# A macaron block (feed-forward, attention, feed-forward) on one core: reciprocal roots by one GpSimd instruction, new orders between the first feed-forward and attention, heads added by GpSimd, another order of the stack transfers

### Which function is being tuned?

```python
x = L0_attn_x                                   # (8, 256, 256), 2048 tokens
x = x + 0.5 * ffn(layernorm(x), router_w, gate_w, up_w, down_w)
x = x + attn(layernorm(x), Wq, bq, Wk, bk, Wv, bv)
x = x + 0.5 * ffn(layernorm(x), router_w, gate_w, up_w, down_w)

def ffn(h, ...):                                # 8 experts, I = 512, top 1
    route = sigmoid(h @ router_w); e = argmax(route)
    return (silu(h @ gate_w[e]) * (h @ up_w[e])) @ down_w[e] * max(route)

def attn(h, ...):                               # causal, 16 heads of 16, 4 key/value groups
    q, k, v = h @ Wq + bq, h @ Wk + bk, h @ Wv + bv
    return softmax(mask(q @ k.T / 4)) @ v
```

### Which lines change?

- The guess and the Newton steps go. VectorE makes only variance + eps, and GpSimd forms the root by one `tensor_tensor` with `ALU.pow` against a tensor of -0.5 (`ln_root`, `round_root`).
- The second load's groups are 1, 1, 2 and 1 batches instead of 1, 3 and 1; batches 0 to 2 are applied by VectorE and batch 3 by GpSimd.
- TensorE's list in the transition: 14 warming matmuls, no longer after the first statistics; more of them between the steps; batch 2 is projected, and batch 3 transposed, ahead of the maxima, where before they lay between them.
- The keys of batches 0 and 1 are cast by VectorE; counts of queries and keys are separate (`a_kh`, `a_kr`, `a_km`, `a_kl`), and landings are counted by two semaphores in turn.
- All key transfers of the first three batches are issued by SyncE, part by part between those of the queries. The first batch's row of maxima is issued by ScalarE. In the loop SyncE issues keys high and middle, the row, the queries, and the key's low part last.
- `a_heads_add` moves to GpSimd for all but the last batch, ahead of the masks of its step; `at` has two buffers; the bank is free when the division is done (`a_hd`).
- In the loop the key's bias moves behind the first reduction, the copy of the maxima behind the third, and TensorE's transposes of values and maxima behind `a_values`.

```diff
-        LN_GROUPS = (((0, BA), (BA, B)), ((0, 1), (1, 4), (4, 5)))
+        LN_GROUPS = (((0, BA), (BA, B)), ((0, 1), (1, 2), (2, 4), (4, 5)))
...
+        def ln_root(k, i):
+            t0, t1 = tiles(k, i)
+            nc.gpsimd.wait_ge(s_st[k], i + 1)
+            nc.gpsimd.tensor_tensor(rsf[:, t0:t1], ve[:, t0:t1], root[:, t0:t1], ALU.pow).then_inc(s_rs[k], 1)
...
             for j in range(XG):
                 gather(l, j)
+                if l == 0 and j == 1:
+                    ln_root(0, 1)
+            if l == 1:
+                round_root(FINAL)
...
         def a_heads_div(n, seen):
             nc.vector.wait_ge(dve, seen[0])
+            if n >= 2:
+                nc.vector.wait_ge(a_x3, n - 1)
...
-        def a_heads_add(n, seen):
+        def a_heads_add(n, eng=nc.gpsimd):
             b, g = divmod(n, NG)
-            nc.vector.wait_ge(dve, seen[0])
+            eng.wait_ge(a_hd, n + 1)
+            if eng is nc.vector:
+                eng.wait_ge(a_x3, n)
...
         @block.sync
         def _(sp):
...
-            a_stack_q(sp, 0)
-            a_stack_k(sp, 0, (2,))
-            for part in range(3):
-                a_stack_q(sp, 1, (part,))
-                a_stack_k(sp, 1, (part,))
-            for part in range(2):
-                a_stack_q(sp, 2, (part,))
-                a_stack_k(sp, 2, (part,))
-            a_max_row(sp, 0)
-            a_stack_q(sp, 2, (2,))
-            a_stack_k(sp, 2, (2,))
+            for b in range(QB):
+                for part in range(3):
+                    a_stack_q(sp, b, (part,))
+                    a_stack_k(sp, b, (part,))
             for b in range(B):
                 if b + 1 < B:
                     a_max_row(sp, b + 1)
                 if b + 3 < B:
-                    a_stack_k(sp, b + 3)
+                    a_stack_k(sp, b + 3, (0, 1))
                     a_stack_q(sp, b + 3)
+                    a_stack_k(sp, b + 3, (2,))
         @block.gpsimd
         def _(p):
...
-            ln_newton(1, 1, seen)
-            ln_apply(2, p)
-            a_split_dve2(1, p)
-            a_split_dve3(1, p)
-            a_split_dve2(2, p)
-            a_split_dve3(2, p)
-            ln_newton(1, 2, seen)
+            ln_root(1, 0)
+            ln_root(1, 1)
+            ln_root(1, 2)
+            ln_root(1, 3)
+            ln_apply(3, p)
+            a_q_rest(2, p)
+            a_k_rest(2, p)
+            a_q_low(2, p)
+            a_k_low(2, p)
             a_mask(0)
             for n in range(NG * B):
+                if 2 <= n < NG * (B - 1) + 2:
+                    a_heads_add(n - 2)
                 if n + 1 < NG * B:
                     a_mask(n + 1)
         @block.scalar
         def _(a):
...
             for b in range(3):
-                ln_evacuate(1, b, PRO_T[b])
+                if b != 1:
+                    ln_evacuate(1, b, PRO_T[b])
                 a_split_act(b, PRO_Q[b])
+                a_q_high(b)
                 a_vt_act(b, PRO_KV[b])
-                a_split_act2(b)
-                a_split_act3(b)
+                if b == 2:
+                    a_k_high(b)
+                a_q_mid(b)
+                if b == 2:
+                    a_k_mid(b)
                 if b == 0:
-                    a_stack_k(a, 0, (0, 1))
+                    ln_evacuate(1, 1, PRO_T[1])
             ln_evacuate(1, 3, PRO_T[3])
+            a_max_row(a, 0)
...
         @block.vector
         def _(v):
...
+            for b in range(2):
+                a_split_k(b, PRO_KV[b])
+                a_k_high(b, v)
+                a_q_rest(b)
+                a_k_rest(b)
+                a_k_mid(b, v)
+                a_q_low(b)
+                a_k_low(b)
+                a_split_v(b, PRO_KV[b])
+                if b == 0:
+                    ln_apply(2)
+            a_split_k(2, PRO_KV[2])
+            a_split_v(2, PRO_KV[2])
...
             for n in range(NG * B):
-                if g == 1 and prep:
-                    a_split_k(b + 3)
                 if n >= 2:
                     a_heads_sum(n - 2, seen)
                 if more:
                     a_max_dve(m, 0)
+                if g == 1 and prep:
+                    a_split_k(b + 3)
                 if n >= 2:
                     a_heads_div(n - 2, seen)
...
-                if n >= 2:
-                    a_heads_add(n - 2, seen)
+                if n - 2 >= NG * (B - 1):
+                    a_heads_add(n - 2, v)
                 if more:
                     a_max_dve(m, 1)
...
                 if more:
                     a_max_dve(m, 2)
+                if g == 1 and b + 1 < B:
+                    a_neg_copy(b + 1)
         @block.tensor
         def _(pe):
...
-            pe.wait_ge(s_st[1], 1)
             warm()
             ln_transpose(1, 0, PRO_T[0])
+            warm(2)
             a_proj_q(0, PRO_Q[0])
             a_proj_kv(0, PRO_KV[0])
             ln_transpose(1, 1, PRO_T[1])
+            warm(3)
             a_vt_pe(0, PRO_KV[0])
+            warm(3)
             a_proj_q(1, PRO_Q[1])
             a_proj_kv(1, PRO_KV[1])
+            ln_transpose(1, 2, PRO_T[2])
+            warm(2)
             a_vt_pe(1, PRO_KV[1])
+            warm(2)
...
+            a_proj_q(2, PRO_Q[2])
+            a_proj_kv(2, PRO_KV[2])
+            a_vt_pe(2, PRO_KV[2])
+            pe.wait_ge(s_xs[1], 3)
+            ln_transpose(1, 3, PRO_T[3])
+            pe.wait_ge(s_one, 16 * (1 + QB))
             for m in range(NG + 3):
                 for u in range(3):
                     a_max_pe(m, u)
-                    if 2 <= m <= NG + 1:
+                    if m < NG + 2:
                         warm(1, bank[0])
```

More of the change, by code:

```diff
@@ L53 @@
 EARLY = 3
-WARM = 10
+WARM = 14
 WARM_FRONT = 8
@@ L309, in macaron @@
         s_one = sem("s_one")
-        s_row = [sem(f"s_row{r}") for r in range(QB)]
+        s_root = sem("s_root")
         dve = sem("dve")
-        pool = sem("pool")
         s_st = [sem(f"s_st{k}") for k in range(3)]
@@ L361, in macaron @@
         a_ql = sem("a_ql")
-        a_qs = [sem(f"a_qs{i}") for i in range(QB)]
-        a_ks = [sem(f"a_ks{i}") for i in range(KB)]
+        a_kh = sem("a_kh")
+        a_kr = sem("a_kr")
+        a_km = sem("a_km")
+        a_kl = sem("a_kl")
+        a_qs = [sem(f"a_qs{i}") for i in range(2)]
+        a_ks = [sem(f"a_ks{i}") for i in range(2)]
         a_a = sem("a_a")
@@ new lines, in a_q_mid, with a_q_low, cast, a_k_high @@
+        def a_q_mid(b, a=nc.scalar):
+            a.wait_ge(a_qr, b + 1)
+            a.copy(qp[:, b % 2, 1], qr[:]).then_inc(a_qm, 1)
+        def a_q_low(b, v=nc.vector):
+            v.wait_ge(a_qm, b + 1)
+            v.tensor_tensor(qp[:, b % 2, 2], qr[:], qp[:, b % 2, 1], ALU.subtract).then_inc(a_ql, 1)
+        def cast(eng, dst, src):
+            return eng.copy(dst, src) if eng is nc.scalar else eng.tensor_copy(dst, src)
+        def a_k_high(b, a=nc.scalar):
+            k_landed(a, b)
+            a.wait_ge(a_k32, b + 1)
+            cast(a, kp[:, b % 2, 0], k32).then_inc(a_kh, 1)
@@ new lines, in a_k_rest, with a_k_mid, a_k_low @@
+        def a_k_rest(b, v=nc.vector):
+            v.wait_ge(a_kh, b + 1)
+            if b >= 1:
+                v.wait_ge(a_kl, b)
+            v.tensor_tensor(kr[:], k32, kp[:, b % 2, 0], ALU.subtract).then_inc(a_kr, 1)
+        def a_k_mid(b, a=nc.scalar):
+            a.wait_ge(a_kr, b + 1)
+            cast(a, kp[:, b % 2, 1], kr[:]).then_inc(a_km, 1)
+        def a_k_low(b, v=nc.vector):
+            v.wait_ge(a_km, b + 1)
+            v.tensor_tensor(kp[:, b % 2, 2], kr[:], kp[:, b % 2, 1], ALU.subtract).then_inc(a_kl, 1)
@@ L1690, in _ @@
             normalise(0, 0)
-            ln_newton(0, 1, seen, v)
             normalise(0, 1)
@@ L1753, in _ @@
                     a_max_dve(m, 2)
-                if g == 2 and b < B - 2:
-                    round_half(b, seen)
+                if g == 1 and b + 1 < B:
+                    a_neg_copy(b + 1)
                 if g == 0 and b + 1 < B:
@@ L1759, in _ @@
                     round_stats_next(b, seen)
-                if g == 2 and b < B - 2:
-                    round_guess(b, seen)
                 if n == LATE:
@@ L1776, in _ @@
                 a_heads_div(n, seen)
-                a_heads_add(n, seen)
+                a_heads_add(n, v)
             ffn_dve(1, seen)
@@ L1867, in _ @@
                     a_scores(n + 1, 2)
+                a_values(n)
+                if g == 1 and b + 3 < B:
+                    a_vt_pe(b + 3)
+                if m < NG * B:
+                    a_max_pe(m, 2)
                 if g == 1:
```

280 lines of the change are left out of this document (90 added, 190 removed).

### Where does the old version spend its time?

The page is one execution under the profiler, slowest core; times in us unless marked ns, Lnnn a source line. Parts: engine busy times, 40 slices in busy tenths (PEclk is TensorE's granted clock), DMA queues, the critical chain, the costliest instruction groups (busy, mean ns, idle before and its releaser), DMA issues.

```text
span 422.3 us, 8291 instructions
## 1 busy us (share of the span) xinstructions
PE 362.7 (86%) x3083; PEld 287.4 (68%) x3083; DVE 246.1 (58%) x734; ACT 142.5 (34%) x296; POOL 170.7 (40%) x286
## 2 busy tenths in 40 slices
PE   8999999999991667697979898788789997999990
PEld 6759899999770444365655565455479997999670
DVE  5788953222223627687869696789975883222220
ACT  3121111111110333476656576458534110111110
POOL 1061115554111513466657672637670112564111
PEclk9699999999996869999899899999999999999996
DMA  8939831289305777206152343600040001289200
GB/s 278 392 103 404 300 138 62 70 300 289 126 16 176 167 82 118 59 9 88 43 80 68 55 90 41 114 26 30 25 120 17 16 26 51 62 293 348 91 14 22
DMA packets 27225, 50.73 MB, mean 120 GB/s; under 512 B 4512, under 2 KB 20772, under 8 KB 26021
## 3 DMA queue, kind: packets, MB, share of 16 engines
q1 hardware_dynamic: 19530, 26.07, 24.0%
q0 software_dynamic: 4512, 21.50, 15.0%
q10 hardware_dynamic: 3136, 2.54, 2.2%
HBM read 35.87 MB, written 6.55 MB: 100 GB/s over the span
## 4 chain that ended last, share of the span: by engine, by line
PE 60%; DVE 12%; DMA 10%; SPq 6%; issue 4%; POOL 3%; ACT 3%; ACTq 1%; POOLq 0%; DVEq 0%
PE bank L1014 25%; PE bank L1040 13%; DMA area<-area 6%; SPq L1331 4%; PE bank L1228 2%; PE bank L830 2%; PE bank L976 2%; PE bank L604 2%; PE bank L1004 2%; PE bank L568 2%; PE bank L1448 1%; SPq L1344 1%; DVE mxa L1403 1%; POOL area L1464 1%; DVE area L1525 1%
## 5 line engine op out<-in xcount | busy, mean ns | idle before, releaser
L1014 PEld LDWEIGHTS bank<-area,W 128*128 128x128 f32 x1024 | 118.9, 192 | 1.3
L1014 PE MATMUL bank<-area,W 128*128 128x128 f32 x1024 | 119.7, 275 | 0.0
L1455 ACT ACTIVATE area<-bank 128x512 f32<-128x512 f32 x96 | 53.2, 598 | 31.5 <-PE bank L1448 31.3
L1177 DVE TENSOR_TENSOR area<-area,bank 128x512 f32<-128x512 f32 x34 | 23.4, 687 | 68.0 <-issue 47.6
L1040 PE MATMUL bank<-W,area 128*128 128x256 f32 x256 | 60.9, 381 | 0.7 <-DVE area L1162 0.7
L1464 POOL TENSOR_SCALAR_AFFINE_SELECT area<-area 128x512 f32<-128x512 f32 x64 | 40.9, 654 | 48.1 <-ACT area L1455 47.8
L1113 ACT ACTIVATE area<-bank 128x512 f32<-128x512 f32 x34 | 20.3, 597 | 97.7 <-PE bank L1014 91.1
L1040 PEld LDWEIGHTS bank<-W,area 128*128 128x128 f32 x256 | 46.1, 190 | 6.7 <-issue 1.8
L1407 DVE TENSOR_REDUCE mxa<-bank 128x2 f32<-128x512 f32 x64 | 42.7, 681 | 1.7 <-PE bank L1392 1.6
L907 POOL DMA_INDIRECT out<-area,sidx x17 | 17.0, 1000 | 63.0 <-DVE area L1162 61.5
L907 POOL DMA_INDIRECT x2d<-area,sidx x17 | 17.0, 1001 | 60.7 <-DVE area L1162 60.7
(11 more groups left out here) (196 smaller groups left out, 563.5 us busy)
## 6 DMA issues: line engine op xcount, KB each, us to landing
W<-wall SPq DMA_DIRECT2D x24, 512.0 KB, 7.3
area<-area SPq DMA_DIRECT2D x48, 128.0 KB
area<-x SPq DMA_DIRECT2D x8, 256.0 KB, 4.9
area<-x2d SPq DMA_DIRECT2D x8, 256.0 KB, 4.4
rows<-area ACTq DMA_DIRECT2D x8, 256.0 KB, 2.3
area<-JV SPq DMA_DIRECT2D x43, 32.0 KB, 2.0
area<-rowsq SPq DMA_DIRECT2D x3, 256.0 KB, 8.8
area<-x,gidx POOLq DMA_INDIRECT x18, 2.8
```

Source lines behind the costliest of these rows:

```text
L1014: last = pe.matmul(ps[:, i * P:(i + 1) * P], W[:, w:w + P], xT[:, j % 2, c, :], start=(c == 0), stop=(c == C - 1))
L1177: v.tensor_tensor(out, sil[:, n % 2, :], bank[2 + n % 2][:], ALU.mult).then_inc(f_h[l], 1)
L1455: a.activation(PT[:, n % 2, u * 512:(u + 1) * 512], bank[u][:], ACT.Exp, scale=D ** -0.5).then_inc(a_e, 1)
```

### What were the times without the change?

| | us |
|---|---|
| median of 3 runs (426.46 to 430.88) | 429.25 |
| the profiled execution, its own time | 424.01 |
| its span, first to last instruction | 422.3 |
| busy: PE / DVE / ACT / POOL | 362.7 / 246.1 / 142.5 / 170.7 |
| chain that ended last: PE / DVE / DMA / SP's queue | 60% / 12% / 10% / 6% |
| first tile's gate matmuls, first feed-forward | from 28.86 |
| second load of the tokens issued | from 130.75 |
| first scores of the loop | 175.85 |
| first tile's gate matmuls, second feed-forward | from 311.09 |

### What did the forecast say?

It took a chain of hand-offs to bound the transition and stack gates the loop; 0.5 + 10.1 + 5.4 + 1.5 + 2.0 = 19.5 us turned 424.0 into 404.5, plus 5.2 us to the median gave 410 us, range 403 to 419.

### What happened to the run time?

Run time went down by 3.2%.

The changed kernel takes **415.5 us** at the median of four runs (414.64 to 423.64), its profiled one among them; the kernel before takes 430.06 at the median of four (426.46 to 435.64), its profiled one not among them. The ratio is 0.968, with a 95% interval of 0.960 to 0.977. The medians take in all runs, while the ratios leave out those in a slower state that some executions of either kernel fall into. The profiled execution of the changed kernel has a span of 414.0 us and a time of 415.87 (before: 422.3 and 424.01).

A forecast was written before the change was run, and what follows sets the result against it.

The forecast's parts named there:

- rival (b): Whole kernel: the loop gives its gain, the transition only half, as batch 2's serial order loses time; 415 us, chance 0.17.
- its own signs: Listed trace signs: gates 17.3 us apart, under 1 us idle TensorE; wrong if masks appear among TensorE's releasers.
- Front and first feed-forward, -0.5: Front root hidden behind the logits wait; half of TensorE's 0.94 us wait for the second normalisation goes: -0.5 us.
- Root, 0.4 us: Each Newton chain becomes one GpSimd pow, taken at 0.4 us, bounded by 0.21 and 3.3 us.
- Rival (d): GpSimd roots: pow is slow; gain eaten at 4.6 us each, 444 at 6 us; a first call could make 414; chance 0.04.
- Transition, -10.1: Second load to first scores: earlier start and quicker row of maxima bring scores at 165.7 instead of 175.85: -10.1 us.
- Loop, -5.4 for SyncE's order: Four loop rounds: queries start 8.6 us after the gate, not 10.8; rounds 17.3 instead of 18.65 us: -5.4 us.
- The key's bias now stands behind a gated reduction: Loop: late key cast holds two exponentials some 0.9 us, covered, so cost nothing; uncovered, 0.9 us in five rounds.
- First round, -1.5: First loop round: -0.8 without a late low part, 0.7 more from reductions no longer idle behind the scores: -1.5 us.
- Additions, -2.0 in the tail: Tail, 276 to 311 us: moving head additions to GpSimd relieves a full VectorE; of 2.7 us, -2.0 taken.
- Hidden ahead of masks: Loop: GpSimd waited 47.8 us for exponentials, so additions finish before the mask's input is there, at no cost.
- the rule against this part: Moved additions: VectorE and GpSimd lock each other out on SBUF, holding up subtractions; sum 1 to 2 us smaller.

The follow-up runs named there:

- the repeat: The changed kernel timed once more, unaltered, against the kernel before on the same chip: 418.74 us, ratio 0.980 (0.974 to 0.986).
- the ninth experiment: Changed kernel with turned maxima and their copy, key's bias and all additions on VectorE put back, SyncE's new order kept: 412.48 us, ratio 0.961 to the kernel before.

### Why was the prediction right?

Forecast 410, range 403 to 419; 415.5 lies in it. It is next to rival (b)'s 415, but by coincidence: (b) has the loop give everything and the transition half, and it was the transition that came nearly whole and the loop that fell short. By its own signs the prediction was not right throughout either: TensorE stands 8.6 us at the gates where under 1 was named, and masks are among its releasers (3.0 us), which it had called a sign of being wrong. Point by point:

**Front and first feed-forward, -0.5.** Right: at 1.99 us for ten columns the root just fits inside the wait for logits, with 0.6 us to spare in the profiled run and 0.2 in the repeat, while in a third (the loop's whole order undone) it ended the wait itself. Over thirteen profiles of changed kernels the first gate matmuls start at 27.3 to 28.3 or at 29.5 to 30.3 us, and before at 28.86, mostly by the clock (below). At the granted clock of the kernel before (0.87) they start at 27.84, 27.91 and 28.26, so the change gives 0.6 to 1.0 us; the wait of 0.94 us for the second normalisation is gone.

**Root, 0.4 us.** The value was too low: 0.72 us for two columns, 1.04 for four, 1.36 for six, 1.99 for ten, so about 0.4 plus 0.16 for each column. Inside the bounds of 0.21 and 3.3. Rival (d) is out: it needed 4.6 us each. The 6 us that it names for a first call were not seen: the first power took 1.99 us, as its ten columns let expect. (It started at 10.00 us; a load hidden in the 8 us before it can't be excluded.)

**Transition, -10.1: measured -8.7.** The mechanism and each landmark held. The copy of the maxima ends 33.0 us after the load (32.5 forecast, 39.7 before), and the scores follow it by 3.4 us (2.5 forecast, 5.4 before). So 0.5 of the missing 1.4 us lies ahead of the copy, where the second batch's rows (1.00 us late) and the root (0.3) were mis-sized and the other estimates had a little room, and 0.9 at the row: its landing was taken from before at 1.85 us and took 3.3 beside the stack transfers. Two of the terms were measured by runs, and they overlap: the ScalarE issues 3.9 us, of which 1.2 is the clock, and the warming matmuls 1.8 us. What the new roots alone are worth here was not measured; no run puts the Newton steps back.

**Loop, -5.4 for SyncE's order: the step that failed is "The key's bias now stands behind a gated reduction ... so I cost it at nothing"**, together with the maxima's copy behind the value bias at +0.5. SyncE's order is worth what was forecast: with all other loop edits undone it takes the rounds from 73.97 to 68.64 us, which is 5.3 us, 17.2 each for the forecast 17.3. The two reordered steps then give back 3.7 to 5 us, and all the other loop edits together 5.1 under the old order of the queue (74.0 to 79.1). I looked for the cover of ScalarE's exponentials and found it there; I did not ask who else waits behind the reordered steps. The path, read from the lists and the waits, is: the key's bias late, its cast late, the key's subtraction and the value bias behind it late, and TensorE, whose transposes of the maxima share a bank that the value bias must have read, stands 1.5 us in front of the row's copy, on which the queue waits. Neither edit shows this when put back alone (72.2 and 73.2 us); only both do (68.5). How much of the 1.0 us per round each link takes was not separated.

**First round, -1.5: +0.2.** Part of what is missing is the same wait at L1382, once (1.3 us): with both steps put back the first round is 24.5 and 24.1 us, against 25.0 to 25.7. The 0.7 us for reductions that no longer idle behind the scores did not come: VectorE's next reduction starts 1.09 us after the first scores in both kernels. The rest is open.

**Additions, -2.0 in the tail: -1.3**, and 1.0 by the experiments (35.1 and 36.5 with the additions on VectorE, 34.1 and 35.5 without, in like kernels; the clock differs little within the pairs, 1.00 against 0.98 and 0.92 against 0.94). "Hidden ahead of masks" held in the rounds, but not in the tail, where TensorE waits 2.0 us once for a mask whose addition waited for a late division. The price is right (0.46 us). On the rule against this part: VectorE's subtraction of two SBUF operands, kr, takes 0.41 us in the transition, where GpSimd is idle, and 0.85 in the changed kernel's loop, where each one stands beside a mask (L1425), as here; the division that reads PSUM takes 0.28 us there in every kernel.
```profile
196.57 0.85 DVE L1253 TENSOR_TENSOR kr<-vT,JV 64x256 f32<-64x256 f32 x1
...
196.31 1.61 POOL L1425 TENSOR_SCALAR_AFFINE_SELECT area<-area 128x512 f32<-128x512 f32 x2 [0.32 <-ACT area L1416]
```
The Trainium skill (SBUF — State Buffer, section "SBUF: two separate sides") says that a VectorE instruction with two SBUF inputs and a GpSimd instruction that reads SBUF exclude each other. The trace agrees for the masks. For GpSimd's normalisation (L486) it does not show it on kr's side: in the ninth experiment kr takes 0.41 us at 213.20 while a normalisation runs from 212.72, which itself takes 1.90 us instead of 1.22. No kr stands beside an addition, and kr takes 0.85 with the additions on VectorE as well, so it is not the additions that hold it.

**From profile to median.** The sum gave 404.5 against a profiled 424.0, and the difference of 5.2 us between that profile and its median was carried over. The changed kernel's profile (415.87) stands at its own median, so the stages account for -8.3 and the medians differ by 14.6. Of the gap, some 4.7 us are clock drops in the changed profile: 2.7 in the second feed-forward, and 2.0 in the front, where the change gives some 0.8 at equal clock. Without them the stages give -13, near the middle of the two measured differences (14.6 and 10.8). Against the forecast of 19.5 the shortfall is 6.5 us: 3.0 rounds, 1.7 first round, 1.4 transition, 0.7 tail, and 0.3 more than forecast at the front. That the median missed by only 5.5 us was partly luck. Profile against profile the forecast was 11.4 us too low (404.5 against 415.87); the 5.2 us carried over stood for a profile of the kernel before that was faster than its median, and the changed kernel's was not.

### What carries over to other kernels?

When a queue's order is changed so that a transfer leaves earlier, list every step that is moved along with it on the other engines, and follow each to the same gate: here the reordered steps took back some 4 of the 5.3 us that SyncE's order gave. Two waits that cover each other give nothing when removed singly, so undo suspects in pairs before calling one harmless. An engine that issues DMAs between its own computations pays for each: five issues in front of one evacuation were 3.9 us on the path, with the clock that fell in the gap. And double a step before calling it hidden, but look at every place where it stands: the doubled roots were free in the transition and the loop, and cost over 1 us at the front, where the single one just fits.

### What did the runs show of the hardware?

**Clock drops that come and go between runs.** The granted clock of TensorE in the front, 0 to 27 us, was 0.81 in some profiles, 0.87 in others and 0.94 in yet others, at the same work: the lower level (0.50, which is 1.2 GHz) began between 12.3 and 12.9 us, between 14.3 and 15.2, or near 16.6. The first gate matmuls come at 27.3 us with 0.94 and at 30.0 to 30.3 with 0.81:
```profile
0.00:27.00 27.00, 25.75 (x164) 19.50 (x165) 15.18 (x66) 6.25 (x10) 5.37 (x10) 0.81 0.75 268
```
is the changed kernel, and the same window of the one with maxima and key bias back is
```profile
0.00:27.00 27.00, 25.71 (x176) 17.89 (x176) 16.46 (x71) 6.67 (x12) 7.74 (x12) 0.94 0.77 273
```
In the second feed-forward it is alike: 110.9 to 112.0 us in four of the changed kernels, with a granted clock of 0.98 to 1.00 in its first 55 us, and 113.9 to 114.7 in the other nine, with 0.94 or 0.95; before, 111.2 with 1.00. A comparison of two single profiles carries up to 3 us of this at the front and up to 4 in the second feed-forward. Whether the change makes the drops more frequent can't be said from one profile of the kernel before.

**A small power on GpSimd** (tensor by tensor, fp32, 128 partitions) takes 0.72 us for two columns and 0.16 for each further one, where one instruction of the Newton steps, of two or four columns, takes 0.2.

**A row of 8 KB, issued by ScalarE, lands 2.3 to 3.7 us** after its issue starts with stack transfers of SyncE's queue in flight (3.3 in the changed kernel), and after 1.9 us with that queue held. The rows that SyncE itself issues in the loop land in 1.8 us at the median.
